# Source one-hots of eight steps in one comparison: the count-matrix build of a four-layer graph kernel

## The chip, the cores and the metric

The kernel runs on one core of a Trainium2 chip. The core has five engines with a queue of instructions each: TensorE (matmuls), VectorE, ScalarE, GpSimd and SyncE, which meet only through semaphores. The metric is the device time of one execution in microseconds, as the median of several runs. Beside it there is one profiled execution, whose trace gives every time quoted below.

## What is computed

Four graph layers follow each other on 3125 nodes with 256 features and 53125 edges, each with its residual and a layer norm. The last two layers sum over incoming edges, and need only how often node s is joined to node d:

```
x = _layernorm(x + _L0_gnn_ref(x, src, dst, edge_weight, W, b))
x = _layernorm(x + _L1_gnn_ref(x, edge_attr_8, Wq, Wk, Wv, Wo, src, dst))     # attention over edges
x = _layernorm(x + _L2_gnn_ref(x, ..., src, dst, edge_type_16))               # segment_sum(h[src] + rel[type], dst), GRU
x = _layernorm(x + _L3_gnn_ref(x, stack([src, dst]), W1, b1, W2, b2, ...))    # two gcn_conv:
    #   agg = segment_sum(h[src] * dinv[src] * dinv[dst], dst)
```

## The kernel before

The nodes are padded to 25 blocks of 128. For the last two layers the kernel builds a dense count matrix A (source by destination) once, in 125 tiles: a tile is one block of 128 sources by five blocks of destinations, 640 columns. The edges have been sorted by tile and cut into T2 = 544 steps of up to 128 edges, one edge per partition. In a step, an edge's source within its block becomes a one-hot row of 128 columns (`ohs`), its destination within the five blocks a one-hot row of 640 (`ohd`), both bf16. The product of the two, summed over the 128 edges, is added to the tile in PSUM: two matmuls of 320 columns.

Four engines work at this. VectorE makes the one-hots, by comparing a row of counting numbers (`iota_h`, float16) with the edge's number (`cells`, float32, two per step): line 1760 the destinations, line 1761 the sources. TensorE does the steps (lines 1174 to 1187). ScalarE copies a finished tile out of PSUM and clears its slot (lines 835, 837), and SyncE sends the tile to memory (`tab_A`). After the loop GpSimd brings tiles back for the dense matmuls of line 981.

The order is that of the code; there is no scheduler. `ohs` has U = 8 slots, `ohd` four, and PSUM four. VectorE waits with `b_step` until step t - 4 is done before it makes the one-hots of step t. TensorE's loop is unrolled in groups of eight steps: at the head of a group line 1176 loads sixteen registers from memory on the chip, two for each step, the PSUM slot and the number of tiles that must have been cleared before.
Of the kernel before, what the change touches and what calls it, by code (L numbers as in the profile page):

```python
# [7 lines left out]
BF16 = mybir.dt.bfloat16  # L8
F16 = mybir.dt.float16
ALU = mybir.AluOpType  # L10
# [4 lines left out]
P = 128  # L15
# [4 lines left out]
U = 8  # L20
# [8 lines left out]
GW = GT * P  # L29
GH = GW // 2  # L30
# [92 lines left out]
def gnn_kernel(nc, x, src, dst, edge_attr, edge_type, edge_weight, w0, b0, wq, wk, wv, wo, rel,  # L123
# [14 lines left out]
    E, H = edge_attr.shape  # L138
# [7 lines left out]
    T = -(-2 * (-(-E // (2 * P)) + NB - 1) // GRP) * GRP  # L146
# [8 lines left out]
    T2 = -(-(-(-E // P) + NK - 1) // U) * U  # L155
# [18 lines left out]
    with ExitStack() as ctx:  # L174
        def sb(name, shape, dt=F32):
            return ctx.enter_context(nc.sbuf_tensor(name, shape, dt))

        def sem(name):
            return ctx.enter_context(nc.semaphore(name))
# [12 lines left out]
        S = sb("S", [P, T * H])  # L192
# [5 lines left out]
        cellp = sb("cells", [P, 2 * T2])  # L198
# [24 lines left out]
        oh = sb("oh", [P, U, P])  # L223
# [127 lines left out]
        PSA = ctx.enter_context(nc.psum_tensor("PSA", [P, 8 * 512], F32))  # L351
# [4 lines left out]
        sk = S[:, 2 * T2:3 * T2].bitcast(I32)  # L356
        ohd = S[:, 3 * T2:3 * T2 + 4 * GW // 2].bitcast(BF16).rearrange("p (r n) -> p r n", n=GW)
        o2 = 3 * T2 + 4 * GW // 2
        ohs = S[:, o2:o2 + U * P // 2].bitcast(BF16).rearrange("p (r n) -> p r n", n=P)
        assert o2 + U * P // 2 <= T * H  # L360
        iota_h = gru[:, 0:GW // 2].bitcast(F16)
        iota_w = gru[:, GW // 2:GW // 2 + GW].bitcast(I32)

        def pairs(t):
            return column(cellp, t, 2, 0, 2)
# [3 lines left out]
        def s_(name):  # L369
            if name not in block_sems:  # L370
                block_sems[name] = sem(name)
            return block_sems[name]
# [35 lines left out]
        b_in, b_cc, b_step, b_ev, b_stg, b_oh = (s_(n) for n in ("b_in", "b_cc", "b_step", "b_ev", "b_stg", "b_oh"))  # L408
# [27 lines left out]
        def settle(eng):  # L436

            eng.sem_inc(passed, 1)

        def loaded(eng, row, t, most):

            _, values = nc.values_load_multi_w_load_instructions(column(row, t, 1, 0, U), engines=[eng],
                                                                 bass_reorder=False)
            return [v.with_bounds(min_val=0, max_val=most) for v in values]
# [187 lines left out]
        for n, (_, r) in zip(("w0", "wq", "wk", "wv", "wo", "ih", "hh"), WMATS):  # L633
            WCOL[n] = o
            o += r
# [260 lines left out]
        def _(pe):  # L896
# [47 lines left out]
            def take():  # L944
                pe.sem_inc(p0.used, AHEAD)
                pe.wait_ge(s_("take_tab"), 1)
                for t in range(TS):

                    r = t % U
                    if r == 0:  # L950
                        _, at = nc.values_load_multi_w_load_instructions(
                            tz[:, 2 * t:2 * (t + U)], engines=[ET.PE], min_val=0, max_val=512 * (SLOTS + 3),
                            skip_runtime_bounds_check_because="both columns are clamped when the table is made",
                            bass_reorder=False)
                    tile, slot = at[2 * r:2 * r + 2]
                    pe.wait_ge(p0.added, tile & 255)
                    pe.wait_ge(p0.oh, t + 1)
                    settle(pe)
                    row = t % GR
                    pe.wait_ge(p0.rows[row], p0.base[row] + t // GR * 16 + 16)  # L960
                    pe.matmul(PSA[:, bass.ds(slot, D)], oh[:, r, :], G[:, row, 0:D], start=False, stop=True,  # L961
                              skip_group_check=True).then_inc(p0.used, 1)
                pe.wait_ge(s_("p_clip"), 1)
                pe.matmul(PS[2][0:H, 0:T], ident[:, 0:1].to_broadcast([P, H]), dstc, start=True, stop=True)
                pe.matmul(PS[3][0:H, 0:T], ident[:, P - 1:P].to_broadcast([P, H]), dstc, start=True, stop=True
                          ).then_inc(s_("p_ends"), 1)
                pe.wait_ge(s_("p_row"), 1)
                pe.matmul(PS[0][0:H, 0:T], ones[0:1, 0:H], prod_row, start=True, stop=True).then_inc(s_("p_ends"), 1)
                pe.wait_ge(s_("p_done"), 1)
# [144 lines left out]
            for s in range(-2, NP + LAG):  # L1114
                g, r = s // GP - 1, s % GP
# [58 lines left out]
            for t in range(T2):  # L1174
                if t % U == 0:
                    _, at = nc.values_load_multi_w_load_instructions(
                        kz[:, 2 * t:2 * (t + U)], engines=[ET.PE], min_val=0, max_val=1024 * (SLOTS - 1),
                        skip_runtime_bounds_check_because="both columns are clamped when the table is made",
                        bass_reorder=False)
                k, slot = at[2 * (t % U):2 * (t % U) + 2]  # L1180
                pe.wait_ge(b_ev, k & 255)
                pe.wait_ge(b_oh, t * 2 + 2)
                settle(pe)
                pe.matmul(PSA[:, bass.ds(slot, GH)], ohs[:, t % U, :], ohd[:, t % 4, 0:GH],  # L1184
                          start=False, stop=True, skip_group_check=True)
                pe.matmul(PSA[:, bass.ds(slot + 512, GH)], ohs[:, t % U, :], ohd[:, t % 4, GH:GW],  # L1186
                          start=False, stop=True, skip_group_check=True).then_inc(b_step, 1)

            pe.wait_ge(b_ev, SLOTS + NK)
# [20 lines left out]
            for i in range(7):  # L1210
                n = min(512, NB * P - 512 * i)
# [74 lines left out]
        def _(dve):  # L1286
# [388 lines left out]
            for s in range(NP + LAG + 1):  # L1675
                g, r = s // GP - 1, s % GP
# [71 lines left out]
            for at, n in ((0, 512), (512, T2 - 512)):  # L1748
                pair = cellp[:, 2 * at:2 * (at + n)].rearrange("p (t c) -> p t c", c=2)
# [7 lines left out]
            def ends(t, r, turn):  # L1757
                pair = pairs(t)
                dve.wait_ge(b_step, t + 5)
                dve.tensor_scalar(ohd[:, r % 4, :], iota_h, pair[:, 1:2], None, ALU.is_equal).then_inc(b_oh, 1)  # L1760
                dve.tensor_scalar(ohs[:, r, :], iota_h[:, 0:P], pair[:, 0:1], None, ALU.is_equal).then_inc(b_oh, 1)  # L1761

            for t in range(T2):
                ends(t, t % U, t // U)

            for i in range(7):
                n = min(512, NB * P - 512 * i)
# [106 lines left out]
```

## Time and profile before

| | us |
|---|---|
| median of 3 runs | 3344.83 (3344.5 to 3352.2) |
| the profiled execution | 3346.67 |
| its span, first to last instruction | 3345.0 |
| TensorE busy in the span | 2567.2 (77%) |
| VectorE busy | 1950.6 (58%) |
| ScalarE busy | 944.1 (28%) |
| GpSimd busy | 1292.7 (39%) |

Busy times are those of a whole execution, in which many stages follow each other; what a change in one stage is worth is read from that stage. Times in the views count from the start of the span. PE is TensorE, PEld its weight loads, PEldq what its sequencer runs by itself (waits, registers, addresses), DVE VectorE, ACT ScalarE, POOL GpSimd, SP SyncE; L1184 is line 1184.

### The profile page before, as it was taken

Reading aid. Unit: us, or ns where it says so; the run is one execution under the profiler, and the core shown is the slowest. Engines: PE = TensorE matmul, PEld = TensorE weight load, DVE = VectorE, ACT = ScalarE, POOL = GpSimd, SP = SyncE. Lnnn points to the kernel's source line nnn. Section 1 sums busy time; section 2 is a strip of 40 time slices with the busy share of each in tenths; the row PEclk is TensorE's granted clock in tenths of the full one; section 3 lists DMA queues with packets and bytes.
Section 4 is the critical chain, followed back from the end, with each engine's and each line's share of the span. In section 5 each row is a group of like instructions: output and inputs, shape, how many; then the busy total and the mean of one; then the engine's idle time right before and its main releaser. Section 6 shows DMA issues by size and latency. Waiting matters only on the chain.

```text
span 3345.0 us, 48467 instructions
## 1 busy us (share of the span) xinstructions
PE 2567.2 (77%) x10109; PEld 1609.4 (48%) x10111; DVE 1950.6 (58%) x5629; ACT 944.1 (28%) x2558; POOL 1292.7 (39%) x1595
## 2 busy tenths in 40 slices
PE   1057777775997877777777776777769999989998
PEld 1034444343775655555555554323336665446654
DVE  5856666764664348888888887777760004550003
ACT  1012222221001345555555541355520003550000
POOL 0747777776552045555555540000002220003443
PEclk7568878888998989999999996677889998999998
DMA  3044432223883156666655561133324541007886
GB/s 108 0 121 108 111 106 96 101 97 114 259 258 118 49 167 158 159 158 160 158 157 158 159 146 74 56 125 124 127 91 143 148 141 55 1 1 231 264 280 221
DMA packets 311980, 443.78 MB, mean 133 GB/s; under 512 B 178514, under 2 KB 217392, under 8 KB 310998
## 3 DMA queue, kind: packets, MB, share of 16 engines
q0 software_dynamic: 100144, 332.85, 33.0%
q1 hardware_dynamic: 207640, 105.25, 11.4%
q10 hardware_dynamic: 3982, 3.24, 0.3%
q8 instruction: 84, 1.38, 0.2%
q14 instruction: 130, 1.06, 0.1%
HBM read 326.29 MB, written 121.27 MB: 134 GB/s over the span
## 4 chain that ended last, share of the span: by engine, by line
PE 46%; DVE 20%; issue 11%; DMA 10%; POOL 8%; ACT 4%; SPq 2%; DVEq 0%; POOLq 0%; ACTq 0%
PE PSA L981 16%; DMA tab_m<-arena,posi 6%; POOL tab_m L484 5%; PE PSA L1078 5%; PE PSA L1079 4%; DVE S L1760 4%; PE PSA L1068 3%; PE PSA L1069 3%; PE PSA L936 3%; PE PSA L961 3%; DMA arena<-tab_m 2%; PE PSA L1184 2%; DVE S L1761 2%; PE PSA L1186 1%; DVE work L1651 1%
## 5 line engine op out<-in xcount | busy, mean ns | idle before, releaser
L527 POOL DMA_DIRECT2D arena<-tab_A x375 | 201.4, 537 | 1085.7 <-PE PSA L981 618.6
L512 POOL DMA_INDIRECT arena<-tab_kv,srci x464 | 438.7, 945 | 368.2 <-DVE work L1651 266.5
L484 POOL DMA_INDIRECT tab_m<-arena,posi x464 | 452.5, 975 | 181.0 <-issue 94.3
L1008 PE MATMUL PSA<-arena,ohT 128*128 x928 | 361.8, 481 | 44.0 <-DVE arena L1431 25.3
L1431 DVE TENSOR_SCALAR arena<-PSA,rec 128x256 f32<-128x256 f32 x464 | 223.9, 483 | 174.1 <-DMA tab_m<-arena,posi 161.8
L673 ACT COPY ohT<-PSA 128x128 f32<-128x128 f32 x464 | 123.0, 265 | 626.5 <-PE PSA L999 619.3
L981 PE MATMUL PSA<-arena 128*128 128x384 f32 x1000 | 274.6, 438 | 6.8 <-DMA arena<-tab_A 6.8
L981 PE MATMUL PSA<-arena,Q 128*128 128x384 f32 (+1 forms) x1000 | 276.9, 436 | 2.6 <-DMA arena<-tab_A 1.3
L1184 PE MATMUL PSA<-S 128*128 128x320 bf16 x544 | 204.5, 376 | 95.8 <-DVE S L1761 58.8
L1760 DVE TENSOR_SCALAR S<-gru,cells 128x640 bf16<-128x640 f16 x544 | 209.7, 386 | 79.4 <-PE PSA L1186 76.8
L1078 PE MATMUL PSA<-work,S 128*128 128x280 f32 x464 | 182.0, 476 | 88.1 <-issue 59.8
L961 PE MATMUL PSA<-arena,oh 128*128 128x256 f32 x896 | 209.9, 387 | 50.5 <-DVE oh L1456 48.0
L730 ACT ACTIVATE ohT<-iota_f,dstl 128x128 f32<-128x128 f32 x464 | 160.9, 394 | 286.1 <-PE PSA L1079 282.4
L999 PE MATMUL PSA<-ident,oh 128*128 128x128 f32 x464 | 157.8, 340 | 100.2 <-DVE oh L1412 97.8
L981 PEld LDWEIGHTS PSA<-arena 128*128 128x128 f32 x1000 | 191.5, 192 | 89.1 <-issue 11.0
L1008 PEld LDWEIGHTS PSA<-arena,ohT 128*128 128x128 f32 x928 | 165.7, 223 | 126.3 <-issue 115.2
L981 PEld LDWEIGHTS PSA<-arena,Q 128*128 128x128 f32 (+1 forms) x1000 | 162.7, 165 | 110.7 <-issue 49.0
L961 PEld LDWEIGHTS PSA<-arena,oh 128*128 128x128 f32 x896 | 166.0, 191 | 94.4 <-issue 73.4
L1456 DVE TENSOR_SCALAR oh<-iota_f,arena,offs 128x128 f32<-128x128 f32 x448 | 146.2, 346 | 103.0 <-PE PSA L961 34.4
L1186 PE MATMUL PSA<-S 128*128 128x320 bf16 x544 | 203.9, 375 | 0.0
L1769 DVE RECIPROCAL S<-S 128x512 f32<-128x512 f32 (+1 forms) x7 | 20.2, 2960 | 298.3 <-ACT S L850 298.3
L1549 DVE TENSOR_TENSOR gru<-arena,PSA 128x512 f32<-128x512 f32 x232 | 158.6, 684 | 60.8 <-PE PSA L1069 45.8
(358 smaller groups left out, 4501.4 us busy)
## 6 DMA issues: line engine op xcount, KB each, us to landing
arena<-tab_A POOLq DMA_DIRECT2D x375, 320.0 KB
tab_A<-arena SPq DMA_DIRECT2D x125, 320.0 KB, 2.1
arena<-tab_m SPq DMA_DIRECT2D x224, 129.0 KB, 3.4
arena<-tab_m POOLq DMA_DIRECT2D x224, 129.0 KB
cells<-tab_m SPq DMA_DIRECT2D x544, 1.0 KB
rec<-tab_rec SPq DMA_DIRECT2D x464, 6.5 KB
tab_m<-arena,posi POOLq DMA_INDIRECT x464
arena<-tab_kv,srci POOLq DMA_INDIRECT x464
```

The costliest lines, as they stand in the source:

```text
L484: pool.indirect_dma_start(tab_m[0:E, :], bass.IndirectOffsetOnAxis(ap=posi[:, t:t + 1], axis=0), G[:, t % GR, :MW], None, bounds_check=E - ...
L512: pool.indirect_dma_start(arena[:, slot * KW:(slot + 1) * KW], None, tab_kv, bass.IndirectOffsetOnAxis(ap=srci[:, t:t + 1], axis=0)).then_ ...
L527: pool.dma_start(AB[:, i % NA, :], tab_A[i % NK // NB, i % NB]).then_inc(ab_in[i % NA], 16)
L730: act.activation(tabs_[:, u % 2, j], iota_f[:, 0:P], ACT.Abs, bias=dstl[:, 2 * u + j:2 * u + j + 1], scale=-1.0).then_inc(s_("a_abs"), 1)
L961: pe.matmul(PSA[:, bass.ds(slot, D)], oh[:, r, :], G[:, row, 0:D], start=False, stop=True, skip_group_check=True).then_inc(p0.used, 1)
L981: last = pe.matmul(PS[banks + 2 * c + h][0:w, 0:to - at], of(s), AB[:, i % NA, at:to], start=(s == 0), stop=(s == NB - 1))
L1008: pe.matmul(PS[4 + r % PR][:, 0:D], ohT[:, r % 4, :], X[:, ds(tile * D, D)], start=True, stop=True).then_inc(s_("send_sel"), 1)
L1078: pe.matmul(ps, ohr[:, v % OHR, 0], sums_in[:, v % 2, 0], start=True, stop=False)
L1184: pe.matmul(PSA[:, bass.ds(slot, GH)], ohs[:, t % U, :], ohd[:, t % 4, 0:GH], start=False, stop=True, skip_group_check=True)
L1186: pe.matmul(PSA[:, bass.ds(slot + 512, GH)], ohs[:, t % U, :], ohd[:, t % 4, GH:GW], start=False, stop=True, skip_group_check=True).then_i ...
L1431: dve.tensor_scalar(G[:, r, 0:D], PS[4 + r % PR][:, 0:D], column(recf, t, RECW, R_W), None, ALU.mult).then_inc(pm.added, 1)
L1760: dve.tensor_scalar(ohd[:, r % 4, :], iota_h, pair[:, 1:2], None, ALU.is_equal).then_inc(b_oh, 1)
```

## The change

VectorE makes the source one-hots of eight steps at once: a comparison of 128 x 8 x 128, with the counting row repeated for each step and each edge's number repeated for each column. It is a tensor_tensor with both operands broadcast, where the single comparison took the number as a scalar per partition. `ohs` moves from `S` to `oh`, where it has sixteen slots in two halves. The first batch stands ahead of the loop; the batch of the next group stands behind the fifth destination one-hot of a group. The batches count on a semaphore of their own, `b_src`, and `b_oh` now counts destination one-hots alone, so that TensorE waits for three semaphores in a step.

```
-        ohs = S[:, o2:o2 + U * P // 2].bitcast(BF16).rearrange("p (r n) -> p r n", n=P)
-        assert o2 + U * P // 2 <= T * H
+        ohs = oh[:, :, :].rearrange("p r n -> p (r n)").bitcast(BF16).rearrange("p (r n) -> p r n", n=P)
+        assert o2 <= T * H and T2 % U == 0
...
                 pe.wait_ge(b_ev, k & 255)
-                pe.wait_ge(b_oh, t * 2 + 2)
+                pe.wait_ge(s_("b_src"), t // U + 1)
+                pe.wait_ge(b_oh, t + 1)
                 settle(pe)
-                pe.matmul(PSA[:, bass.ds(slot, GH)], ohs[:, t % U, :], ohd[:, t % 4, 0:GH],
+                pe.matmul(PSA[:, bass.ds(slot, GH)], ohs[:, t % (2 * U), :], ohd[:, t % 4, 0:GH],
                           start=False, stop=True, skip_group_check=True)
-                pe.matmul(PSA[:, bass.ds(slot + 512, GH)], ohs[:, t % U, :], ohd[:, t % 4, GH:GW],
+                pe.matmul(PSA[:, bass.ds(slot + 512, GH)], ohs[:, t % (2 * U), :], ohd[:, t % 4, GH:GW],
                           start=False, stop=True, skip_group_check=True).then_inc(b_step, 1)
...
                 dve.wait_ge(b_step, t + 5)
                 dve.tensor_scalar(ohd[:, r % 4, :], iota_h, pair[:, 1:2], None, ALU.is_equal).then_inc(b_oh, 1)
-                dve.tensor_scalar(ohs[:, r, :], iota_h[:, 0:P], pair[:, 0:1], None, ALU.is_equal).then_inc(b_oh, 1)
-
+
+            cell3 = cellp[:, :].rearrange("p (t c) -> p t c", c=2)
+
+            def sources(i):
+                half = i % 2 * U
+                dve.tensor_tensor(ohs[:, half:half + U, :], iota_h[:, None, 0:P].to_broadcast([P, U, P]),
+                                  cell3[:, i * U:(i + 1) * U, 0:1].to_broadcast([P, U, P]), ALU.is_equal
+                                  ).then_inc(s_("b_src"), 1)
+
+            sources(0)
             for t in range(T2):
                 ends(t, t % U, t // U)
+                if t % U == U // 2 and t + U < T2:
+                    sources(t // U + 1)
```

On VectorE, from the last preparations of the cells into the loop, the program before has the two comparisons of a step in turn:

```order
L1753 SCALAR_TENSOR_TENSOR cells<-S,cells 128x32 [waits v_link]
L1760 TENSOR_SCALAR S<-gru,cells 128x640 [waits b_iota,b_step,b_zero,v_link]
L1761 TENSOR_SCALAR S<-gru,cells 128x128
L1760 TENSOR_SCALAR S<-gru,cells 128x640 [waits b_step]
L1761 TENSOR_SCALAR S<-gru,cells 128x128
```

The program of the change has at the same place (its lines 1761 and 1767 are the destinations and the batch):

```order
L1754 SCALAR_TENSOR_TENSOR cells<-S,cells 128x32 [waits v_link]
L1767 TENSOR_TENSOR oh<-gru,cells 128x1024 [waits b_iota,b_zero,v_link]
L1761 TENSOR_SCALAR S<-gru,cells 128x640 [waits b_step] x5
L1767 TENSOR_TENSOR oh<-gru,cells 128x1024
L1761 TENSOR_SCALAR S<-gru,cells 128x640 [waits b_step] x8
```

The first batch has moved ahead of every destination one-hot, and each later one stands between two of them, five behind the head of a group and three ahead of the next head.

On TensorE, at the head of the first group, the program before has this step:

```order
L1176 TENSOR_LOAD rows
L1181 REGISTER_ALU
L1184 ISA [waits b_ev,b_oh]
L1184 MATMUL PSA<-S 128x320
L1186 ISA
L1186 MATMUL PSA<-S 128x320
```

The program of the change has there:

```order
L1176 TENSOR_LOAD rows
L1181 REGISTER_ALU
L1185 ISA [waits b_oh,b_ev,b_src]
L1185 MATMUL PSA<-S,oh 128x320
L1187 ISA
L1187 MATMUL PSA<-S,oh 128x320
```

No instruction has moved, but the step waits for three semaphores.
## Rows read from the trace of the kernel before

**Rows 1.** Busy time by engine, count in brackets, then TensorE's clock share, DMA.

```profile
2130.00:2494.00 364.00, 267.86 (x1089) 110.10 (x1088) 282.77 (x1091) 171.37 (x249) 0.00 (x0) 0.80 0.29 113
```

**Rows 2.** Who waited for whom, 2130 to 2500: us in total, times, longest.

```profile
PEld PSA L1184 <- issue: 235.8, 544, 2.0
...
DVE S L1760 <- PE PSA L1186: 76.8, 90, 1.6
PE PSA L1184 <- DVE S L1761: 58.8, 52, 1.6
PE PSA L1184 <- ACT PSA L837: 23.0, 18, 1.6
```

**Rows 3.** Line 438, 2133 to 2493: ns min/median/max, first and last start.

```profile
L438 PEldq EVENT_SEMAPHORE  x540: 51/51/51, 2133.1 to 2492.9; - x180
```

**Rows 4.** Line 1076, a wait in the attention stage, whole span.

```profile
L1076 PEldq EVENT_SEMAPHORE  x230: 51/2036/3172, 1253.5 to 2028.2; - x115
```

**Rows 5.** Line 1176, the register load, from 2130 to 2240.

```profile
L1176 PEldq TENSOR_LOAD <-rows x19: 1273/1458/1617, 2135.0 to 2235.0; - x19
```

**Rows 6.** Line 1176, the register load, from 2240 to 2493.

```profile
L1176 PEldq TENSOR_LOAD <-rows x48: 1101/1107/1613, 2240.3 to 2488.2; - x48
```

**Rows 7.** Timeline of weight loads: start us, us, what, idle before and its end.

```profile
2257.53 0.10 PEld L1184 LDWEIGHTS PSA<-S 128*128 128x128 bf16 x1 [1.37 <-issue]
2257.65 0.10 PEld L1186 LDWEIGHTS PSA<-S 128*128 128x128 bf16 x1
2258.03 0.10 PEld L1184 LDWEIGHTS PSA<-S 128*128 128x128 bf16 x1 [0.28 <-issue]
...
2261.01 0.10 PEld L1184 LDWEIGHTS PSA<-S 128*128 128x128 bf16 x1 [0.27 <-issue]
```

**Rows 8.** Timeline of VectorE in the same group.

```profile
2258.01 0.39 DVE L1760 TENSOR_SCALAR S<-gru,cells 128x640 bf16<-128x640 f16 x1 [0.76 <-PE PSA L1186]
```

**Rows 9.** Timeline of VectorE at the loop's start.

```profile
2130.55 0.39 DVE L1760 TENSOR_SCALAR S<-gru,cells 128x640 bf16<-128x640 f16 x1
2130.86 0.25 DVE L1761 TENSOR_SCALAR S<-gru,cells 128x128 bf16<-128x128 f16 x1
2131.02 0.38 DVE L1760 TENSOR_SCALAR S<-gru,cells 128x640 bf16<-128x640 f16 x1
```

**Rows 10.** Line 1058 in the stretch 1273.540 to 1273.545.

```profile
L1058 PEldq EVENT_SEMAPHORE  x1: 51/51/51, 1273.5 to 1273.5; - x1
```

**Rows 11.** Line 1066 in the stretch 1273.610 to 1273.617.

```profile
L1066 PEldq EVENT_SEMAPHORE  x1: 51/51/51, 1273.6 to 1273.6; - x1
```

**Rows 12.** Line 1058 in the stretch 1301.020 to 1301.023.

```profile
L1058 PEldq EVENT_SEMAPHORE  x1: 51/51/51, 1301.0 to 1301.0; - x1
```

**Rows 13.** Line 1066 in the stretch 1301.198 to 1301.200.

```profile
L1066 PEldq EVENT_SEMAPHORE  x1: 51/51/51, 1301.1 to 1301.1; - x1
```

**Rows 14.** Timeline of matmuls where the granted clock is at its lower level.

```profile
2255.21 0.47 PE L1186 MATMUL PSA<-S 128*128 128x320 bf16 x1
...
2255.74 0.47 PE L1186 MATMUL PSA<-S 128*128 128x320 bf16 x1
```

**Rows 15.** VectorE's groups by shape: count, busy us, mean ns, idle before.

```profile
L1651 DVE TENSOR_TENSOR work<-arena,Y 128x528 f32<-128x528 f32 x232 | 162.4, 700 | 4.4 <-DVE rF L1640 4.4
...
L1375 DVE TENSOR_TENSOR arena<-iota_f,S 128x5200 bf16<-128x5200 f32 x2 | 11.2, 5575 | 5.8 <-PE PSA L923 5.8
...
L1378 DVE TENSOR_TENSOR arena<-S,bcol 128x1040 bf16<-128x1040 int32 x2 | 2.5, 1232 | 0.0
```

**Rows 16.** Timeline of weight loads at the loop's start.

```profile
2131.34 0.10 PEld L1184 LDWEIGHTS PSA<-S 128*128 128x128 bf16 x1 [1.97 <-issue]
```

**Rows 17.** The chain that ended last, behind the loop: start us, us, what.

```profile
2493.75 0.70 ACT arena L835
...
2494.47 2.15 DMA tab_A<-arena
...
2497.16 3.09 DMA arena<-tab_A
```

## The prediction

> **What bounds the build now.** The change lies in one loop, the 544 steps that build the count matrix, so I read that stretch alone, from outside in. [rows 1] gives it 364 us of the 3345.0 us span. No engine is full in it: VectorE is busy 283 us, TensorE 268 us at a mean granted clock of 0.80 of 2.4 GHz, ScalarE 171 us. Something else sets the pace.
>
> The view of waits says who stands still for whom [rows 2]. The longest entry is TensorE's weight load of line 1184, idle 235.8 us in 544 times, and what ended that idle time is "issue": nothing that the profile shows. VectorE waits 76.8 us for TensorE (line 1760 for 1186); TensorE seems to wait 58.8 us for VectorE (1184 for 1761) and 23.0 us for ScalarE. The two waits between TensorE and VectorE can't both set the pace, and the next rows choose.
>
> TensorE's own waiting instruction (line 438) has 540 records in the loop, of 51 ns at the least, at the median and at the most [rows 3]. Does a wait show in such a record? It does: the same kind of instruction at line 1076, where TensorE truly waits, runs from 51 to 3172 ns [rows 4]. So TensorE never waits for a one-hot or a freed slot from 2133 us on. What the wait view put down to VectorE is the register load at the head of each group of eight steps: 1273 to 1617 ns in the first 19 of these records, 1107 ns at the median in the 48 later ones [rows 5, 6]. The timeline of weight loads shows the same [rows 7]: 1.37 us of idle time at the head of a group, then eight steps whose first loads stand 0.50 us apart on average (2257.53 to 2261.01 in seven steps). VectorE shows the other side [rows 8]: it sat 0.76 us until TensorE had freed a slot at 2258.01, and then starts a step each time TensorE ends one. At the start, unhindered, it makes a step in 0.47 us (2130.55 to 2131.02, [rows 9]). It is ahead and held back.
>
> So **the bound is TensorE's instruction stream**: a register operation, a wait, an address operation, a load with its matmul, an address operation, a load with its matmul; and every eighth step a register load.
>
> **The change part by part.**
>
> *One more instruction on TensorE, 544 times.* A step now waits for three semaphores, b_ev, b_src and b_oh. In the build, the third wait stands as an instruction of its own ahead of the old one. The price must be bounded, since the loop has no such instruction yet. Below: the 51 ns of its record [rows 3]. Above: from a step's second weight load to the next step's first is 0.38 us (2257.65 to 2258.03), from the first to the second 0.12 us (2257.53 to 2257.65) [rows 7]; both contain an address operation, so the register operation and the wait together take 0.26 us. Between these stand two pairs of waiting instructions in a row on TensorE, lines 1058 and 1066. A record of 51 ns that is still there at 1273.540 began after 1273.489, and its successor is there before 1273.617: under 0.128 us apart [rows 10, 11]. The pair at 1301 gives the other bound: the first was there before 1301.023, and the second, still there at 1301.198, began after 1301.147: over 0.124 us [rows 12, 13]. I take 0.125 us, as this is the same instruction in the same place, before another wait. The stream is serial and nothing waits beside it, so nothing hides it: 544 x 0.125 = **+68.0 us**. (By the two wide bounds +27.7 and +141 us.) Where the granted clock is at its lower level, 1.2 GHz, a step's two matmuls take 0.53 us (2255.21 to 2255.74, [rows 14]); that is less than a new step of 0.62 us, so the clock adds nothing.
>
> [...] By the record the sum would be +27.7 us, by the spacing +68.0.
>
> *VectorE's work.* 544 comparisons of 128 columns go; 68 of 1024 columns come. Their price: two earlier operations of two operands and a 16-bit result, 5200 columns in 5575 ns and 1040 columns in 1232 ns [rows 15], give 1.04 ns a column and 0.15 us beside, so 1.22 us. From below, 700 ns for 528 columns of float32 in the same rows, if 1024 columns went at twice that rate. I take 1.22, since the cells are float32. The small comparison costs 0.155 us from its start to the next instruction's (2130.86 to 2131.02, its record of 248 ns overlaps), eight of them 1.24 us [rows 9]. The batch saves VectorE nothing to speak of: a group takes it 8 x 0.31 + 1.22 = 3.70 us against 8 x 0.465 = 3.72. And what it saves, it would spend waiting for TensorE. So **0 us**, as long as TensorE covers it.
>
> *Is it covered?* The batch sits behind the fifth destination one-hot of a group, which waits for the group's first step. From there (2258.01, [rows 8]) VectorE needs 0.31 + 1.22 + 0.39 = 1.92 us until the sixth is made. TensorE's first weight load of the sixth step comes 5 x 0.62 us after that of the first (2257.53), and the wait for the one-hot some 0.38 us ahead of it: 3.10 - 0.38 - 0.48 = 2.24 us after 2258.01. 0.3 us is left, and from there on VectorE makes one every 0.31 us and has its lead back within the group. The half written meanwhile is that of a group TensorE has left. With the cover gone, above some 1.5 us, each excess of the batch costs 68 times itself.
>
> *The start.* The first step needs the batch, then its destination one-hot: 1.22 + 0.31 us against 0.31 + 0.16 us until the next instruction, +1.06 us, once. TensorE's first weight load, at 2131.34 [rows 16], follows the source one-hot that ends at 2130.86 + 0.25 [rows 9], so it moves too: **+1.0 us**.
>
> *After the loop* the last copy at 2493.75, its transfer of 2.15 us and the first load of 3.09 us lead straight into the dense matmuls on the chain [rows 17]; all move by the loop's delay.
>
> Sum: 68.0 + 1.0 = +69.0 us on the profiled execution's 3346.67 us (span 3345.0 plus 1.67), 3415.7. The median of the runs shown is 1.84 us lower, 3344.83: predicted **3414 us**, slower by 2.1%.
>
> **The rivals.**
>
> *The wait costs its record only* (51 ns): 27.7 + 1.0, so 3373 us. For it: the record. Against it: the two pairs. Chance 0.08.
>
> *The wait is hidden*, some slack in TensorE's queue taking it up: 3346 us, up to 3358 where at the old pace of 0.50 us the sixth one-hot comes late (5 x 0.50 - 0.27 - 0.48 = 1.75 against 1.92 us, 68 times). Against it: loads of steps stand evenly apart with idle time before each that nothing but issue ended. Chance 0.05.
>
> *Faster:* the 58.8 us of [rows 2] are real waits for source one-hots. Then making these a group ahead removes them, and the added instruction falls into time that was waited anyway: down to 3287 us. It decides if line 438's records are longer than 51 ns in the loop; they aren't. Chance 0.04.
>
> *Slower still:* the batch takes over 1.5 us with its two broadcast operands, and TensorE waits in every group; at 2.0 us that is 68 x 0.5 = 34 us more, 3448. Against it [rows 15]. Or register loads stay long throughout: 48 x 0.35 = 17 us more, 3431 [rows 5, 6]; all short would be 19 x 0.35 = 7 us less. Chance of over 3432: 0.07.
>
> **How the numbers follow.** The forecast itself has 0.76, and with the register loads either way it lies within 3407 to 3431. The range goes from the record's price to the long loads, 3372 to 3432, and leaves out 0.16. A measurement of this kernel tells about 0.3%, 10 us, from no change. Faster 0.04, within 0.3% 0.05, slower 0.91.
>
> **What would show it.** In the profile after: TensorE has 544 more waiting records, on the line of the b_oh wait, of 51 ns; the first weight loads of steps stand 0.62 us apart instead of 0.50; the loop takes about 433 us instead of 364; VectorE's idle time before the destination one-hots grows while its busy time falls by some 50 us; the batch takes 1.22 us. Wrong would be a spacing below 0.58 us (the wait is cheaper), or waiting records on TensorE well over 51 ns (VectorE late).

## The result, and the profile after

The changed kernel takes 3414.13 us in the median of 4 runs (3406.74 to 3416.78), the kernel before 3346.65 us beside it (4 runs, 3344.5 to 3352.2): 1.0195 times as long, 95% interval 1.0175 to 1.0216. The profiled execution took 3415.01 us, with a span of 3413.4 us, 68.4 us over that of before.

The stretch of the loop, with the columns of [rows 1]:

```profile
2136.00:2555.00 419.00, 304.57 (x1088) 110.00 (x1088) 269.90 (x612) 171.14 (x248) 0.00 (x0) 0.71 0.26 98
```

It lasts 419 us, where before it was 364. VectorE does less (270 us), TensorE's matmuls stretch at a lower mean clock (0.71), and no engine is full. Who waits for whom, the view of [rows 2]:

```profile
PEld PSA L1185 <- issue: 295.2, 544, 3.3
...
DVE S L1761 <- PE PSA L1187: 143.4, 276, 2.3
PE PSA L1185 <- ACT PSA L837: 39.2, 30, 1.8
PE PSA L1185 <- DVE S L1761: 37.3, 46, 2.4
```

"Issue" ahead of a step's first weight load grew from 235.8 to 295.2 us, and VectorE waits for TensorE almost twice as long as before. Now TensorE's sequencer, with the columns of [rows 3]: the added instruction first, on line 1183, then the old one.

```profile
L1183 PEldq EVENT_SEMAPHORE  x544: 51/51/51, 2136.7 to 2554.0; - x182
...
L438 PEldq EVENT_SEMAPHORE  x544: 51/51/51, 2136.8 to 2554.1; - x182
```

In the kernel before, the other records of TensorE's sequencer in this loop are these:

```profile
L1176 PEldq TENSOR_LOAD <-rows x68: 1101/1146/1617, 2126.9 to 2488.2; - x68
...
L1181 PEldq ALU_OP  x544: 32/32/36, 2128.0 to 2492.8; - x182
...
L1184 PEldq FUSED_REGOPS  x544: 42/42/48, 2131.2 to 2493.1; - x182
...
L1186 PEldq FUSED_REGOPS  x544: 46/46/52, 2131.4 to 2493.2; - x182
```

That is a register load for each group of eight steps, 68 in 544, from the tile `rows` (by the code sixteen columns of it, two for each step), and in each step one register operation and two address operations, with a weight load behind each of these. One step of that trace has the register operation at 2257.690, the wait of line 438 at 2257.782, the address operation of line 1184 at 2257.933 and its weight load at 2258.025, those of line 1186 at 2258.053 and 2258.149.

There are 544 more waiting records in the changed kernel, and not one of either kind is longer than 51 ns: nothing is ever late for TensorE, neither a batch nor a destination one-hot. (Of the 37.3 us that the wait view gives to VectorE, 34.3 lie at the heads of groups, where the registers are loaded.) The timeline of weight loads, as in [rows 7], in the middle of the loop:

```profile
2301.76 0.10 PEld L1185 LDWEIGHTS PSA<-S,oh 128*128 128x128 bf16 x1 [0.46 <-issue]
2301.88 0.10 PEld L1187 LDWEIGHTS PSA<-S,oh 128*128 128x128 bf16 x1
2302.35 0.10 PEld L1185 LDWEIGHTS PSA<-S,oh 128*128 128x128 bf16 x1 [0.37 <-issue]
2302.47 0.10 PEld L1187 LDWEIGHTS PSA<-S,oh 128*128 128x128 bf16 x1
2302.94 0.10 PEld L1185 LDWEIGHTS PSA<-S,oh 128*128 128x128 bf16 x1 [0.36 <-issue]
```

These steps stand 0.59 us apart; from the second load of a step to the first of the next it is 0.47 us, where [rows 7] have 0.38. Over the whole loop, within groups, steps are 0.61 us apart on average, where before it was 0.51. The lower mean clock has no part in that: a step takes 0.609 us on average where the granted clock is at its lower level throughout (0.50 of full speed, 294 steps), and 0.614 us where it is at the higher one (1.00, 109 steps). VectorE in the same group, as in [rows 8]:

```profile
2300.33 0.39 DVE L1761 TENSOR_SCALAR S<-gru,cells 128x640 bf16<-128x640 f16 x1 [1.20 <-PE PSA L1187]
2300.64 1.22 DVE L1767 TENSOR_TENSOR oh<-gru,cells 128x1024 bf16<-128x1024 f16 x1
2301.77 0.97 DVE L1761 TENSOR_SCALAR S<-gru,cells 128x640 bf16<-128x640 f16 x3
2303.10 0.39 DVE L1761 TENSOR_SCALAR S<-gru,cells 128x640 bf16<-128x640 f16 x1 [0.36 <-PE PSA L1187]
```

It makes the batch in 1.22 us, then three destination one-hots without a break, and is ahead again: the next one already waits for TensorE. The records of the batch and of the register load, which answer to [rows 15] and [rows 5, 6]:

```profile
L1767 DVE TENSOR_TENSOR oh<-gru,cells x68: 1216/1218/1225, 2135.1 to 2544.8; 128x1024 bf16<-128x1024 f16 x68
...
L1176 PEldq TENSOR_LOAD <-rows x68: 1101/1107/1720, 2131.4 to 2548.4; - x68
```

The loop's length can be read from one row of each kernel, the first and the last start of a step's first weight load. Of the kernel before, and of the changed one:

```profile
L1184 PEld LDWEIGHTS PSA<-S x544: 95/96/116, 2131.3 to 2493.2; 128*128 128x128 bf16 x182
```

```profile
L1185 PEld LDWEIGHTS PSA<-S,oh x544: 95/103/106, 2137.0 to 2554.4; 128*128 128x128 bf16 x182
```

361.9 us became 417.4: 55.5 us more over 544 steps, 0.102 us each. From the first matmul that clears PSUM (line 1170, 2127.1 before and 2131.5 after) to this first load it is 4.2 us before and 5.5 after, the later start. Behind the loop the chain of [rows 17] is as long as it was:

```profile
2555.14 0.70 ACT arena L835
...
2555.86 2.15 DMA tab_A<-arena
...
2558.55 3.10 DMA arena<-tab_A
```

So from the clearing matmul to the first dense one it is 430.3 us instead of 373.3, +57.0. That isn't all of the 68.4. The loop already began 4.4 us later, and the first dense pass takes longer, which no step of the prediction has. That pass in the kernel before, with the columns of [rows 1]:

```profile
2500.40:2788.20 287.80, 286.30 (x1040) 198.65 (x1041) 0.00 (x0) 7.07 (x20) 69.02 (x129) 0.99 0.50 147
```

And in the changed kernel, with two of five short stretches in it that the kernel before has only once:

```profile
2561.80:2855.50 293.70, 292.20 (x1041) 201.94 (x1041) 0.00 (x0) 7.06 (x20) 69.01 (x129) 0.97 0.49 144
...
2568.40:2571.80 3.40, 3.40 (x8) 2.08 (x7) 0.00 (x0) 0.00 (x0) 0.00 (x0) 0.50 0.08 33
2626.50:2629.90 3.40, 3.40 (x8) 2.10 (x7) 0.00 (x0) 0.00 (x0) 0.00 (x0) 0.51 0.05 17
```

The pass has the same matmuls, and takes 293.7 us instead of 287.8. In five stretches, 58 us apart, the granted clock falls to its lower level, 0.50 to 0.51 in the two rows above, though TensorE is busy without a gap (3.40 of 3.40 us), before the fall too; each follows the eight matmuls of 16 rows with which a group of block columns begins (line 1200 before, 1201 after). The rest of the span adds 1.1 us: 4.4 + 57.0 + 5.9 + 1.1 = 68.4.

### The profile page after: what moved, and what is told of

Read it like the earlier page. It is cut to its first block, busy times and chain, and to the rows that moved or that the text cites. A ratio compares the mean times of both kernels' runs of the same rounds, so it can differ in the third digit from the quotient of the medians.

```text
span 3413.4 us, 48534 instructions
## 1 busy us (share of the span) xinstructions
PE 2617.7 (77%) x10109; PEld 1622.7 (48%) x10111; DVE 1935.9 (57%) x5153; ACT 944.7 (28%) x2558; POOL 1292.9 (38%) x1595
## 4 chain that ended last, share of the span: by engine, by line
PE 49%; DVE 16%; issue 11%; DMA 9%; POOL 8%; ACT 4%; SPq 2%; DVEq 0%; POOLq 0%; ACTq 0%
PE PSA L981 16%; DMA tab_m<-arena,posi 5%; PE PSA L1078 5%; POOL tab_m L484 5%; PE PSA L1185 5%; PE PSA L1079 3%; PE PSA L1068 3%; PE PSA L1187 3%; PE PSA L1069 3%; PE PSA L961 3%; PE PSA L936 3%; DMA arena<-tab_m 2%; DVE work L1652 1%; POOL S L477 1%; DVE oh L1457 1%
## 5 line engine op out<-in xcount | busy, mean ns | idle before, releaser
L1185 PE MATMUL PSA<-S,oh 128*128 128x320 bf16 x544 | 216.8, 399 | 115.9 <-ACT PSA L837 39.2
L1761 DVE TENSOR_SCALAR S<-gru,cells 128x640 bf16<-128x640 f16 x544 | 199.3, 385 | 147.0 <-PE PSA L1187 143.4
L1187 PE MATMUL PSA<-S,oh 128*128 128x320 bf16 x544 | 223.6, 411 | 0.0
L1185 PEld LDWEIGHTS PSA<-S,oh 128*128 128x128 bf16 x544 | 55.0, 101 | 295.2 <-issue 295.2
```

The source lines that it names most:

```text
L1185: pe.matmul(PSA[:, bass.ds(slot, GH)], ohs[:, t % (2 * U), :], ohd[:, t % 4, 0:GH], start=False, stop=True, skip_group_check=True)
L1187: pe.matmul(PSA[:, bass.ds(slot + 512, GH)], ohs[:, t % (2 * U), :], ohd[:, t % 4, GH:GW], start=False, stop=True, skip_group_check=True). ...
```

## The experiments

The theory is that the whole loss in the loop is one more instruction on TensorE in each step, and that the batch neither gains nor costs there. The first rival blames the batch; a second says that the loss comes from the number of waits. The kernel before ran beside each set of experiments. Its median was 3348.56 us beside the third wait alone, the wait at the head of a group and the one count; 3346.55 us beside four and five waits and the two kernels that wait in every second step; and 3347.23 us beside the delays and the six slots.

**The third wait alone.** The kernel before, which waits in each step for one more semaphore that was reached before the loop began.

```
                 pe.wait_ge(b_ev, k & 255)
+                pe.wait_ge(s_("b_zero"), 1)
                 pe.wait_ge(b_oh, t * 2 + 2)
```

> The kernel before, with a third wait in each of TensorE's 544 steps, on a semaphore (b_zero) that has had its value since before the loop; nothing else is changed, VectorE makes its one-hots as before. Theory (the added waiting instruction on TensorE is the whole loss): the loop from its first to its last step grows by 544 x 0.106 = 58 us, as the trace after shows 0.106 us from the new waiting record to the old one; about 3404 us, 1.7% over before. If the 11 us by which the change lost more than that belong to the wait, 3414. Rival (the batch of eight or the move of the one-hots to the other buffer costs): under 3375.

Measured: 3404.33 us, 1.0161 (1.0146 to 1.0177).

```profile
L1185 PEld LDWEIGHTS PSA<-S x544: 94/103/107, 2130.6 to 2548.1; 128*128 128x128 bf16 x182
```

The loop takes 417.5 us, that of the changed kernel to 0.1 us, with every one-hot made as before. So the batch has no part in the loop's loss. The first dense pass takes 293.9 us here too, with the five stretches. The trace is still 7.5 us shorter than that of the changed kernel: 5.3 us of this lie ahead of the clearing matmul, in stages that the change does not touch.

**Two more waits, and three more.** The same with further semaphores that have long been reached: `fcb` makes it four waits in a step, and in a kernel of its own `n3_deg` makes it five.

```
                 pe.wait_ge(b_ev, k & 255)
+                pe.wait_ge(s_("b_zero"), 1)
+                pe.wait_ge(s_("fcb"), 1)
+                pe.wait_ge(s_("n3_deg"), 1)
                 pe.wait_ge(b_oh, t * 2 + 2)
```

 Theory (the price is that of the instruction, not of the wait): as with one more wait, 3404 us. Rival (each wait costs): twice as much over before, 3460.

> The kernel before, with three more waits in each step, on semaphores that have had their value for long; that makes three waiting instructions, two more than before. Theory (TensorE's instruction stream sets the pace, so each instruction adds its 0.103 us): the loop grows by 2 x 56 = 112 us, with the 6 us more that the first dense pass took in all changed kernels 3466. Rival (part of the price was a one-time loss, or there is slack): under 3440.

Measured: 3406.76 us (1.0174, 1.0151 to 1.0196) with four waits, and 3460.87 us (1.0338, 1.0319 to 1.0357) with five. First the loads with four, then those with five and the three waiting instructions of a step there, lines 1184 and 1185 the added ones:

```profile
L1186 PEld LDWEIGHTS PSA<-S x544: 95/103/105, 2136.7 to 2554.4; 128*128 128x128 bf16 x182
```

```profile
L1187 PEld LDWEIGHTS PSA<-S x544: 95/104/107, 2132.9 to 2613.2; 128*128 128x128 bf16 x182
...
L1184 PEldq EVENT_SEMAPHORE  x544: 51/51/51, 2129.5 to 2612.8; - x182
...
L1185 PEldq EVENT_SEMAPHORE  x544: 51/51/51, 2132.5 to 2612.9; - x182
...
L438 PEldq EVENT_SEMAPHORE  x544: 51/51/51, 2132.6 to 2613.0; - x182
```

**The third wait only at the head of a group.** The changed kernel, where seven steps of eight wait for two semaphores.

```
-                pe.wait_ge(s_("b_src"), t // U + 1)
+                if t % U == 0:
+                    pe.wait_ge(s_("b_src"), t // U + 1)
```

> The changed kernel, with the wait for b_src in the first step of each group of eight alone (it covers the other seven), so 68 added waiting instructions instead of 544. Theory: 68 x 0.106 = 7 us and the start's 1 us, 3354; up to 12 us more if the sixth destination one-hot comes late behind the batch at the old pace of steps (0.18 us in each group), 3366. Rival (the batch itself costs TensorE time): 3395 or more.

Measured: 3368.59 us, 1.0059 (1.0043 to 1.0074).

```profile
L438 PEldq EVENT_SEMAPHORE  x544: 51/51/395, 2132.2 to 2508.0; - x182
```

```profile
L1186 PEld LDWEIGHTS PSA<-S,oh x544: 94/102/107, 2132.4 to 2508.3; 128*128 128x128 bf16 x182
```

The loop takes 375.9 us, 14.0 more than before. The 68 instructions that are left make 7 us of it, at 0.102 us each. Now that steps come faster, some records of line 438 are longer than 51 ns, up to 395: 52 of them, 5.7 us in all, and every one in the sixth step of its group. Those are waits for the sixth destination one-hot, which the batch delays. The time came out above what was expected, and the first dense pass is why: 293.7 us, +5.9 again.

**One count for both kinds of one-hots.** The changed kernel, where the batches count on `b_oh` too, so that a step waits for two semaphores.

```
-                pe.wait_ge(s_("b_src"), t // U + 1)
-                pe.wait_ge(b_oh, t + 1)
+                pe.wait_ge(b_oh, t + 2 + min((t + U // 2 - 1) // U, T2 // U - 1))
...
-                                  ).then_inc(s_("b_src"), 1)
+                                  ).then_inc(b_oh, 1)
```

> The changed kernel, where the batches count on b_oh like the destination one-hots, so that a step has two waits again in one instruction and none is added. Theory: 3347 us plus the start's 1 us, plus up to 12 us where the sixth destination one-hot comes late: 3348 to 3360. Rival (VectorE's smaller number of instructions gains something once the wait is gone): below 3335. Rival (batch costs): over 3390.

Measured: 3357.61 us, 1.0025 (1.0015 to 1.0036).

```profile
L1184 PEld LDWEIGHTS PSA<-S,oh x544: 94/97/107, 2131.2 to 2497.1; 128*128 128x128 bf16 x182
```

Without the instruction the loop takes 365.9 us, 4.0 more than before. By the starts of its first loads, the sixth step of a group follows the fifth after 620 ns on average. In the second trace of the kernel before (the next experiment), whose other steps within a group keep the pace that they have here, it follows after 538 ns. So the sixth one-hot is 0.08 us late. The records of line 438 say the same: behind the loop's first, 44 are longer than 51 ns, all in the sixth step, and the excess is 5.6 us in all; somewhat shorter register loads, 1.23 us on average instead of 1.25, take 1.5 us off it. So the batch gains nothing even where it costs no instruction; what is left of its loss is 4 us in the loop, from the late one-hot, 1.1 us at the start, and the first dense pass, 293.7 us again.

**The kernel before once more.**

> The kernel before unchanged, for a second profile of it. The trace after has TensorE's loop 56.7 us longer than before, but the stages ahead of it end 4.5 us later and those behind it take 7 us more, in code that the change does not touch. Theory (drift between executions): this profile differs from the first by several us in the same stages, some 5 us ahead of the loop or behind it. Rival (the change lengthens the stages behind the loop, by the state in which it leaves TensorE's clock): this profile has them within 1 us of the first.

Measured: 3349.65 us, one run. Its loop takes 361.9 us again, and its first dense pass 287.8, with one stretch at the lower clock. The stages ahead of the loop took 1.7 us longer and those behind the pass 1.2. Over all 14 traces the first load of line 1170 starts between 2125.6 and 2132.4 us. In the kernel with one count it starts at 2125.6 us, and in the delayed changed kernel below at 2127.0, though both have the changed kernel's code ahead of it; in the kernel before it was 2126.7. So the 4.4 us ahead of the changed kernel's loop are what varies between executions, and not the change. The dense pass took the same 287.8 us twice; its 5.9 us ask for a cause of their own.

**Is it the place of the pass in time?** The kernel before, and the changed one, with 16 further `settle(pe)` ahead of the first dense matmul.

```
+                    if i == 0:
+                        for _ in range(16):
+                            settle(pe)
```

> The kernel before, with 16 empty semaphore instructions on TensorE ahead of its first dense matmul, so that the dense pass starts some 1.5 us later and nothing else changes. In the changed kernels so far the first dense pass takes 294 us with five stretches of 3.4 us at the lower clock, in both profiles of before 288 us with one. Theory (how the stretches lie against the eight small matmuls of each column group decides, not what the loop did): a shift by 1.5 us can bring the five stretches into the kernel before: 293 to 295 us. Rival (the changed loop leaves something behind): 287 to 289 us, whatever the shift.

> The changed kernel, with the same 16 instructions ahead of its first dense matmul. Theory (position decides): a shift by 1.5 us can take the five stretches away, 287 to 290 us. Rival (the changed loop leaves something behind): 294 us and five stretches.

Measured: 3353.73 us for the kernel before, delayed (one run), and 3411.02 us for the changed one (one run). Two of the five stretches in the kernel before, delayed, with the columns of [rows 1]:

```profile
2511.90:2515.40 3.50, 3.50 (x8) 2.33 (x7) 0.00 (x0) 0.00 (x0) 0.00 (x0) 0.51 0.00 0
2569.90:2573.40 3.50, 3.50 (x8) 2.33 (x7) 0.00 (x0) 0.00 (x0) 0.00 (x0) 0.51 0.03 6
```

The kernel before, with nothing changed but a delay of 2 us, has the five stretches too, and its pass takes 294.0 us. So neither the batch nor the added wait is needed for them; a pass that falls later is enough. (The delay also leaves TensorE idle for 9.0 us ahead of the pass instead of 6.8; the eight kernels without the delay that have the five stretches show them with 6.8 to 6.9.) The delayed kernel after kept its five (294.2 us), so that half, taking them away by a shift, wasn't shown. What the place is can be read from the clock at the start of the pass. In the kernel before:

```profile
2500.40:2505.50 5.10, 5.10 (x9) 2.98 (x10) 0.00 (x0) 0.00 (x0) 2.18 (x5) 0.50 0.85 282
2505.50:2508.90 3.40, 3.40 (x13) 2.14 (x12) 0.00 (x0) 0.00 (x0) 0.33 (x1) 1.00 0.47 160
2508.90:2512.30 3.40, 3.40 (x14) 2.32 (x14) 0.00 (x0) 0.00 (x0) 0.54 (x1) 1.00 0.20 44
```

And in the changed kernel, ahead of the row at 2568.40 that stands above:

```profile
2561.80:2565.00 3.20, 3.20 (x6) 2.11 (x7) 0.00 (x0) 0.00 (x0) 1.97 (x4) 0.50 0.80 270
2565.00:2568.40 3.40, 3.40 (x12) 1.92 (x12) 0.00 (x0) 0.00 (x0) 0.54 (x1) 1.00 0.88 291
```

The first 16-row matmuls come 3.8 to 4.5 us into the pass. In the changed kernel and the nine experiments with five stretches, the clock had risen 3.1 to 4.4 us into it; in the two runs of the kernel before 5.1 us, behind the beginning of that group, and there is one; in two others (five waits, and six slots below) 12.5 us, and there is none. This order holds in all 14 traces, but no experiment set the clock's rise by itself; why it is so stays open.

**Half as many waits.** If a waiting instruction and its register operation cost TensorE time in each step, leaving some out of the kernel before should gain it back: TensorE waits in every second step for two.

```
-                pe.wait_ge(b_ev, k & 255)
-                pe.wait_ge(b_oh, t * 2 + 2)
-                settle(pe)
+                if t % 2 == 0:
+                    pe.wait_ge(b_ev, at[2 * (t % U) + 2] & 255)
+                    pe.wait_ge(b_oh, t * 2 + 4)
+                    settle(pe)
```

> The kernel before, where TensorE waits at every second step for both steps' one-hots and for the slot of the second one's tile, so that 272 of 544 pairs of register operation and waiting instruction go. VectorE is unchanged. Theory (the instruction stream is the bound): 272 x (0.092 + 0.150) = 66 us less, 3283 us, up to 3295 where the dense pass loses 6 us and the lower clock (0.53 us for a step's two matmuls) holds part of the steps. Rival (VectorE's 0.465 us a step, or its ring of four slots, holds the loop as the wait view's 58.8 us have it): over 3325.

Measured: 3317.55 us, 0.9903 (0.988 to 0.9926).

```profile
L438 PEldq EVENT_SEMAPHORE  x272: 51/122/1259, 2134.2 to 2462.9; - x136
...
PEld PSA L1185 <- issue: 183.7, 268, 2.4
...
PE PSA L1185 <- DVE S L1762: 72.1, 134, 1.6
DVE S L1761 <- PE PSA L1187: 65.0, 67, 1.5
```

Faster, but by half of what the instructions were worth: from clearing to dense 340.4 us, 33 less, which is between the theory and its rival. Line 438's records now have a median of 122 ns: TensorE truly waits, for VectorE, which runs within a group without a break and stands only while the registers are loaded (67 times), because it has four slots to run ahead. Behind the first, these records hold 33 us beyond their 51 ns each, which is about what is missing from the 66 us of the theory. So in part of each group the bound has passed to VectorE.

**The same with the batch.** The kernel with one count, waiting in every second step.

```
-                pe.wait_ge(b_ev, k & 255)
-                pe.wait_ge(b_oh, t + 2 + min((t + U // 2 - 1) // U, T2 // U - 1))
-                settle(pe)
+                if t % 2 == 0:
+                    pe.wait_ge(b_ev, at[2 * (t % U) + 2] & 255)
+                    pe.wait_ge(b_oh, t + 3 + min((t + U // 2) // U, T2 // U - 1))
+                    settle(pe)
```

> The same with the batches of eight, counted on b_oh (so without a third wait). Theory: VectorE's total is the same, but the batch stands in the middle of a group: after the first step's end it needs 0.31 + 1.22 + 0.39 = 1.92 us until the sixth destination one-hot, and TensorE asks for that at the fifth step already, 4 x 0.37 - 0.27 - 0.48 = 0.7 us after the same moment; 1.2 us late in each of 68 groups, 82 us: about 3365. Rival (VectorE never matters in this loop): 3283 to 3295, as without batches.

Measured: 3356.68 us, 1.0035 (1.0023 to 1.0047). VectorE in one group, then TensorE's loads of the same group:

```profile
2301.22 1.22 DVE L1767 TENSOR_TENSOR oh<-gru,cells 128x1024 bf16<-128x1024 f16 x1
2302.36 0.97 DVE L1761 TENSOR_SCALAR S<-gru,cells 128x640 bf16<-128x640 f16 x3
```

```profile
2301.46 0.10 PEld L1185 LDWEIGHTS PSA<-S,oh 128*128 128x128 bf16 x1
2301.58 0.10 PEld L1187 LDWEIGHTS PSA<-S,oh 128*128 128x128 bf16 x1
2302.98 0.10 PEld L1185 LDWEIGHTS PSA<-S,oh 128*128 128x128 bf16 x1 [1.30 <-issue]
```

All that the waits gave is gone, 38 us from clearing to dense against the kernel without the batch: TensorE stands 1.30 us in the middle of the group, for a one-hot that is queued behind the batch. There is one such wait in each of the 68 groups, 1.15 us on average, where 1.2 us were worked out; the kernel without the batch had 33 us of waits already, so the whole loss is smaller than the 82 us expected. Where nothing covers it, the batch costs.

**Six destination slots**, so that VectorE runs through the register load; the single source one-hots move to `oh`, for the room.

```
-                dve.wait_ge(b_step, t + 5)
-                dve.tensor_scalar(ohd[:, r % 4, :], iota_h, pair[:, 1:2], None, ALU.is_equal).then_inc(b_oh, 1)
+                dve.wait_ge(b_step, t + 3)
+                dve.tensor_scalar(ohd[:, t % 6, :], iota_h, pair[:, 1:2], None, ALU.is_equal).then_inc(b_oh, 1)
```

The first of these two kernels waits in every second step; the other in every fourth, for four.

> The kernel with a wait at every second step, with six slots of destination one-hots instead of four (the source one-hots move to the other buffer to make room). Theory (with fewer waiting instructions the loop is held by VectorE, which fills its four slots and then stands still during TensorE's register load): VectorE may run two steps further ahead, and a group falls towards TensorE's 8 x 0.487 - 4 x 0.242 + 1.27 = 4.2 us: from the first matmul that clears PSUM to the first dense one some 300 us instead of 340, about 3280 us. Rival (the four slots do not hold it, or the lower clock does): within 10 us of the four-slot kernel's 3318.

> Six slots, and the wait at every fourth step, for four steps at once. Theory: 408 pairs of register operation and waiting instruction less than before; TensorE's own time for a group falls to 3.7 us, VectorE's is 3.72 us, so the two are even; but a wait for four one-hots leaves VectorE only two slots ahead, so part of the gain goes: 3260 to 3295 us. Rival (TensorE's stream alone decides): 3349 - 99 = 3250 or less.

Measured: 3290.02 us (0.9829, 0.9811 to 0.9848) and 3295.3 us (0.9834, 0.9809 to 0.9859). The first, with its stretch and its waits:

```profile
2130.00:2440.00 310.00, 211.71 (x1089) 110.89 (x1088) 260.26 (x1091) 172.52 (x250) 0.57 (x1) 0.92 0.35 133
```

```profile
DVE S L1761 <- PE PSA L1187: 43.1, 63, 1.1
```

And TensorE's waiting records, of the first kernel and of the second:

```profile
L438 PEldq EVENT_SEMAPHORE  x272: 51/51/1401, 2130.2 to 2434.3; - x136
```

```profile
L438 PEldq EVENT_SEMAPHORE  x136: 51/237/2172, 2136.1 to 2440.8; - x136
```

With every second wait and six slots the kernel is 57 us faster than before, and none here is clearly faster. VectorE is busy 260 of 310 us and stands only 43.1 us for TensorE. But TensorE no longer waits for it either: behind the loop's first, three of these records are longer than 51 ns, by 0.5 us in all, so TensorE's stream sets the pace again. From clearing to dense it is 315.4 us, where 300 were worked out; register loads of 1.38 us on average, where 1.27 was taken, make 7 us of that, and the rest stays open. The second kernel has half as many waiting instructions, and gains nothing by it: its loop takes 303.9 us against 302.9. Its wait for four one-hots at once, in the middle of a group, comes too early for VectorE; 67 records hold 35 us of waiting. Its time lies just above the 3260 to 3295 us that were expected.

## Why the prediction was right, and where it wasn't

The time came out as forecast, but not by the sum that was on record; that the two agree so closely is luck.

*The bound*: right. TensorE's stream sets the pace; one instruction in it moved the loop, and removing the batch didn't.

*One more instruction on TensorE, 544 times*: the step that failed, by its size. It was priced at 0.125 us, +68.0 us; it costs 0.102 us, +55.5 us. In the trace of after, line 1183 begins at 2302.593 and line 438 at 2302.699: 106 ns apart, and 105 or 106 ns in 509 of 544 steps. The pairs of [rows 10 to 13], of another stage, do stand 125 or 126 ns apart in 139 of 230 places; the same form of instruction was taken for the same price. By 106 ns it would be 57.7 us; register loads that were somewhat shorter, 1.21 us on average instead of 1.25, took 2.7 us off that. Why the two stages differ no run shows. The sign on record, steps 0.62 us apart and not under 0.58, was too coarse to find this: 0.61 us was measured. That a wait shows in the record, which line 1076 told, the loop's own line 438 shows too: in the kernel with half the waits its records have a median of 122 ns and go up to 1259 ns.

*VectorE's work*: right in time: 1.22 us for the batch were worked out from [rows 15], and the median of its 68 records is 1.218 us. Wrong was that VectorE's busy time falls by some 50 us: it fell by 13, from 282.8 to 269.9. The 248 ns records of the small comparison overlap their neighbours (one begins at 2130.86, the next instruction at 2131.02, [rows 9]), so their sum was never time to be had; by the prediction's own 3.70 against 3.72 us a group hardly anything was to fall.

*Is it covered?*: right. No record of line 438 exceeds 51 ns in the changed kernel, and at the old pace (one count) the sixth one-hot is 0.08 us late, where 0.17 was worked out.

*The clock adds nothing*: right, by the 0.609 and 0.614 us at its two levels. The traces give these as 0.50 and 1.00 of full speed. At the lower one, matmuls of 320 columns start 0.267 us apart (two in 0.53 us, [rows 14]), 1.2 columns a ns. At the higher one, in the kernel with six slots and a wait at every fourth step, they start 0.137 us apart (2301.02 to 2301.84 in six), 2.3 columns a ns:

```profile
2301.02 0.30 PE L1187 MATMUL PSA<-S,oh 128*128 128x320 bf16 x1
...
2301.84 0.30 PE L1187 MATMUL PSA<-S,oh 128*128 128x320 bf16 x1
```

No trace has the levels in GHz. The prediction's 1.2 and 2.4 GHz are an estimate: the 1.2 columns a ns of half speed, at a column in a cycle, and its double.

*The start*: +1.3 us for 1.0.

*After the loop* "all move by the loop's delay": the chain of [rows 17] did; the dense pass behind it did not merely move, it fell into another pattern of the clock, +5.9 us.

So 57.0 us where 69.0 were forecast, and 11.4 us from what the sum lacked: the dense pass, the later beginning, and 1.1 us of the rest. They happen to make up for the price. By what the experiments show, the change costs 57 us in its loop; the later beginning varies between executions of the same code, and the dense pass hangs on where it falls.

## What to carry to other kernels

Before adding a semaphore to a step, count the waits on the engine that sets the pace: here a third wait was a whole instruction of 0.102 us, and one count for both kinds of one-hots, which VectorE makes in a fixed order, took no instruction at all. Here waiting records that were all at their floor of 51 ns went with a stream that was itself the limit; then fewer waits gained, until the other engine's lead ran out, and its slots had to grow with them. A saving on the engine that waits was worth nothing, and its batch delayed what was queued behind it.

## What was not expected of the hardware

The same 1000 dense matmuls take 287.8 us in two runs of the kernel before (one stretch at the lower clock), 289.7 in two kernels (none, but the clock rises 12.5 us into the pass) and 293.6 to 294.3 in ten (five); with 2 us of delay ahead of it the pass took 6 us longer. Eight matmuls of 16 rows, with TensorE busy throughout, were followed by a stretch of 3.4 us at the lower clock, 0.50 to 0.51 of full speed; in the row at 2565.00, just ahead of the first fall, TensorE is busy 3.40 of 3.40 us, so here it took no idle time. And two waiting instructions in a row mostly stood 105 or 106 ns apart in one loop (509 of 544 pairs) and 125 or 126 ns in another stage (139 of 230).
